# Setup order of an eight-core attention block: matrices in 16 pieces, position tables between units

### Which function is being tuned?

```
def conv_block(x):                       # x: 4 x 96 x 256 x 256, normalised over channels
    V, QK = conv1x1(x, Wv, bv), conv1x1(x, Wqk, bqk)
    q, k, v = windows_of(roll(concat(QK, V)))            # 8x8 windows
    attn = (q * SCALE) @ k.T
    bias = relu(REL @ Wm1 + bm1) @ Wm2 + bm2             # REL: relative positions
    out  = softmax(attn + bias + MASK) @ v
    conv = depthwise5x5(reflect_pad(V), Wdw) + bdw
    return conv1x1(conv + unroll(out), Wp, bp)

x = x + conv_block(channel_norm(x))
x = x + qlinear(relu(qlinear(token_norm(x), W1, b1)), W2, b2)
```

### Which lines change?

ScalarE no longer issues the eight loads of matrices before its first computation: each of its first 16 rounds over units issues two loads, of six channels of `conv_own` and of `conv_halo`. SyncE loads the small position tables right behind unit 0, the weights two at a time behind each of units 4 to 9, and `wv` ahead of units 2 and 3. TensorE makes the position tables' second product in eight parts behind units' values and the bias at unit 12; ScalarE stores that product in round 11; VectorE makes the constants after unit 15 instead of unit 3. GpSimd zeroes only the paddings of `v_own`.

```diff
--- before.py
+++ after.py
@@ -42,6 +42,7 @@
 CHUNK = 24
 XIN_RING, XN_RING, T_RING = 4, 3, 7
 LAG = 2
+BIAS_AT, PIECE = 12, 6
 STEPS = UN + LAG + 4
 VH = HD + 1
 
@@ -313,18 +314,20 @@
                 sp.dma_start(flat(xin[u % XIN_RING]), xr[band * UNITS + u]).then_inc(s_xin[u % XIN_RING], 16)
 
             load_x(0, 0, False)
-            sp.dma_start(ident_s[:], ident).then_inc(s_ident, 16)
-            sp.dma_start(win[C:C + 1, :, :].rearrange("p b k -> p (b k)"), ones).then_inc(s_ones, 16)
             for dst, src in [(rel_s, rel), (wm1_s, wm1), (wm2_s, wm2), (bm2_s, bm2), (ones_s, ones[:, 0:128])]:
                 sp.dma_start(dst, src).then_inc(s_positions, 16)
-            for u in range(1, XIN_RING):
+            sp.dma_start(ident_s[:], ident).then_inc(s_ident, 16)
+            load_x(0, 1, False)
+            sp.dma_start(win[C:C + 1, :, :].rearrange("p b k -> p (b k)"), ones).then_inc(s_ones, 16)
+            sp.dma_start(wv_s[:], wv).then_inc(s_wv, 16)
+            for u in range(2, XIN_RING):
                 load_x(0, u, False)
-            loads = [(wv_s, wv), (pick_s, pick), (masks_s, masks), (w1_f, w1), (w2_f, w2), (b2_f, b2), (cols[:, 3:6], b1),
+            loads = [(pick_s, pick), (masks_s, masks), (w1_f, w1), (w2_f, w2), (b2_f, b2), (cols[:, 3:6], b1),
                      (wqk_s, wqk), (wva_s, wva), (wp_s, wp), (cols[0:C, 1:2], bdw), (cols[:, 12:16], edges)]
-            for n, (dst, src) in enumerate(loads):
-                sp.dma_start(dst if isinstance(dst, bass.AP) else dst[:], src).then_inc(s_wv if n == 0 else s_weights, 16)
             for u in range(XIN_RING, UNITS):
                 load_x(0, u, False)
+                for dst, src in loads[2 * (u - XIN_RING):2 * (u - XIN_RING) + 2]:
+                    sp.dma_start(dst if isinstance(dst, bass.AP) else dst[:], src).then_inc(s_weights, 16)
             sp.wait_ge(s_setup_done, 1)
 
             def body(band, wrap, nxt):
@@ -389,32 +392,42 @@
                     pe.wait_ge(s_ve, u - 2)
                 values(u, u % 3)
 
-            pe.wait_ge(s_positions, 16 * 5)
-            for k in range(2):
-                mm(ps[:, k, 0:225], wm1_s[:, 128 * k:128 * k + 128], rel_s, start=True, stop=True).then_inc(s_hid, 1)
-            for i in range(WS):
-                o = ps[0:120, 2, 3 * i:3 * i + 3]
+            def positions():
+
+                pe.wait_ge(s_positions, 16 * 5)
                 for k in range(2):
-                    if i == 0:
-                        pe.wait_ge(s_hid_e, k + 1)
+                    mm(ps[:, 3 + k, 0:225], wm1_s[:, 128 * k:128 * k + 128], rel_s, start=True, stop=True).then_inc(s_hid, 1)
+
+            def near(i):
+
+                o = ps[0:120, 7, 3 * i:3 * i + 3]
+                for k in range(2):
+                    pe.wait_ge(s_hid_e, k + 1)
                     mm(o, hid[:, k, 15 * (7 - i):15 * (15 - i)], wm2_s[:, k, :], start=(k == 0), stop=False)
-                last = mm(o, ones_s[:, 0:120], bm2_s, start=False, stop=True)
-            last.then_inc(s_near, 1)
+                mm(o, ones_s[:, 0:120], bm2_s, start=False, stop=True).then_inc(s_near, 1)
+
+            def bias():
+
+                pe.wait_ge(s_near_e, 1)
+                pe.wait_ge(s_weights, 16 * 11)
+                for half in range(2):
+                    for j in range(WS):
+                        last = mm(ps[64 * half:64 * half + 64, 3, 24 * j:24 * j + 24], pick_s[:, half, j, :], near_s,
+                                  start=True, stop=True)
+                last.then_inc(s_bias, 1)
+
+            positions()
             pe.wait_ge(s_ident, 16)
-            for u in range(3):
-                first_turn(u)
-            pe.wait_ge(s_near_e, 1)
-            pe.wait_ge(s_weights, 16 * 11)
-            for half in range(2):
-                for j in range(WS):
-                    last = mm(ps[64 * half:64 * half + 64, 3, 24 * j:24 * j + 24], pick_s[:, half, j, :], near_s,
-                              start=True, stop=True)
-            last.then_inc(s_bias, 1)
+            first_turn(0)
+            first_turn(1)
             pe.wait_ge(s_wv, 16)
-            first_values(0)
-            for u in range(3, UNITS):
+            for u in range(2, UNITS):
                 first_turn(u)
                 first_values(u - 2)
+                if u < 2 + WS:
+                    near(u - 2)
+                if u == BIAS_AT:
+                    bias()
             for u in range(UNITS - 2, UNITS):
                 first_values(u)
             pe.wait_ge(s_setup_done, 1)
@@ -475,7 +488,7 @@
                                       stop=(k == n - 1))
                     last.then_inc(s_cv, 1)
 
-                pe.wait_ge(s_mats, 16 * 8)
+                pe.wait_ge(s_mats, 16 * 2 * C // PIECE)
                 for g in range(len(groups) + OPEN):
                     if g < len(groups):
                         from_own(g)
@@ -659,15 +672,9 @@
                         last = put(head, 2 + row, 0, n - head)
                 last.then_inc(s_ve, 1)
 
-            for c in range(0, C, CHUNK):
-                act.dma_start(conv_own[:, c:c + CHUNK, :], own[:, c:c + CHUNK, :]).then_inc(s_mats, 16)
-            for c in range(0, C, CHUNK):
-                act.dma_start(conv_halo[:, c:c + CHUNK, :], halo[:, c:c + CHUNK, :]).then_inc(s_mats, 16)
-            for k in range(2):
-                act.wait_ge(s_hid, k + 1)
-                nc.scalar.activation(hid[:, k, :], ps[:, k, 0:225], ACT.Relu).then_inc(s_hid_e, 1)
-            act.wait_ge(s_near, 1)
-            copy(near_s, ps[0:120, 2, 0:24]).then_inc(s_near_e, 1)
+            for part in range(2):
+                act.wait_ge(s_hid, part + 1)
+                nc.scalar.activation(hid[:, part, :], ps[:, 3 + part, 0:225], ACT.Relu).then_inc(s_hid_e, 1)
             act.wait_ge(s_ones, 16)
             act.wait_ge(s_zeros, 1)
             for k in range(UNITS + 3):
@@ -677,6 +684,13 @@
                     store_x(k - 2, turn_bank(k - 2))
                 if k >= 3:
                     store_values(k - 3, (k - 3) % 3)
+                c, n = PIECE * k, PIECE
+                if c < C:
+                    act.dma_start(conv_own[:, c:c + n, :], own[:, c:c + n, :]).then_inc(s_mats, 16)
+                    act.dma_start(conv_halo[:, c:c + n, :], halo[:, c:c + n, :]).then_inc(s_mats, 16)
+                if k == BIAS_AT - 1:
+                    act.wait_ge(s_near, WS)
+                    copy(near_s, ps[0:120, 7, 0:24]).then_inc(s_near_e, 1)
 
             def body(band, wrap, nxt):
                 act.wait_ge(s_ve, units_of(wrap))
@@ -845,7 +859,7 @@
 
             for u in range(UNITS):
                 unit(u)
-                if u == 3:
+                if u == BIAS_AT + 3:
                     constants()
                     dve.sem_inc(s_setup_done, 1)
             for tile in finish(UNITS - 1):
@@ -953,7 +967,9 @@
                 pool.wait_ge(s_stat, count)
                 gp.tensor_tensor(small[:, k, 2, lo:hi], small[:, k, 1, lo:hi], power[:, lo:hi], ALU.pow).then_inc(s_rl, 1)
 
-            gp.memset(v_own[:], 0.0)
+            gp.memset(v_own[:, 0:PAD], 0.0)
+            gp.memset(view(v_own, PAD + ROW - 1, 128, (ROW, WROWS + 2)), 0.0)
+            gp.memset(v_own[:, PAD + (WROWS + 2) * ROW:], 0.0)
             gp.memset(v_all, 0.0)
             gp.memset(h16_all, 0.0).then_inc(s_zeros, 1)
             for u in range(UNITS):
```

### What did one profiled run look like?

The page is one execution under the profiler, slowest core; times in us unless marked ns, Lnnn a source line. Parts: engine busy times, 40 slices in busy tenths (PEclk is TensorE's granted clock), DMA queues, the critical chain, the costliest instruction groups (busy, mean ns, idle before and its releaser), DMA issues. The chain is left out here.

```text
span 999.2 us, 34774 instructions; the slowest of 8 cores (982.7 to 999.2 us)
## 1 busy us (share of the span) xinstructions
PE 823.3 (82%) x13965; PEld 635.9 (64%) x13965; DVE 691.1 (69%) x2417; ACT 594.7 (60%) x1220; POOL 586.0 (59%) x515
## 2 busy tenths in 40 slices
PE   0678888999976888999977988999977797789984
PEld 0566766677754766677755866677755585667762
DVE  0276168999975157999986167899977025478887
ACT  0158037889854046889864046889854103679984
POOL 4133025788885024788886025788887100479998
PEclk9999989999987879999996988999986687999996
DMA  9622611112112711122121611112113360001111
GB/s 270 190 80 65 137 50 42 51 57 73 59 63 64 118 49 50 34 73 68 55 65 57 134 53 41 45 62 74 54 61 95 53 113 23 18 18 53 54 50 55
DMA packets 45860, 70.63 MB, mean 71 GB/s; under 512 B 6976, under 2 KB 44552, under 8 KB 45184
## 3 DMA queue, kind: packets, MB, share of 16 engines
q1 hardware_dynamic: 39073, 51.82, 18.6%
q10 hardware_dynamic: 6624, 16.54, 6.3%
HBM read 41.55 MB, written 12.58 MB: 54 GB/s over the span
## 5 line engine op out<-in xcount | busy, mean ns | idle before, releaser
L616 ACT ACTIVATE kept<-ps 64x256 f32<-64x256 f32 (+3 forms) x384 | 188.0, 490 | 198.2 <-issue 117.9
L616 ACT ACTIVATE area<-ps 128x384 f32<-128x384 f32 (+4 forms) x449 | 221.1, 552 | 132.3 <-PE ps L606 50.6
L954 POOL TENSOR_TENSOR small<-small,power 128x4 f32<-128x4 f32 (+3 forms) x109 | 143.7, 1318 | 94.1 <-DVE small L775 91.3
L984 POOL TENSOR_TENSOR area<-area 128x768 f32<-128x768 f32 x64 | 94.1, 1470 | 89.7 <-DVE area L896 89.3
L781 DVE TENSOR_SCALAR area<-kept,meanvar,small 128x96 f32<-128x96 f32 x315 | 139.1, 496 | 0.3 <-issue 0.3
L860 DVE COPY v_own<-ps 128x476 f32<-128x476 f32 (+2 forms) x58 | 37.9, 657 | 135.3 <-PE ps L473 135.3
L374 PE MATMUL ps<-wv_s,win 97*64 97x96 f32 x1428 | 94.8, 282 | 32.9 <-ACT win L616 28.5
L939 DVE TENSOR_SCALAR area<-area,cols 128x512 f16<-128x512 f16 x192 | 111.6, 634 | 0.2
L1007 POOL CAST area<-area 128x1536 fp8e5<-128x1536 f16 x64 | 96.7, 1511 | 24.8 <-DVE area L939 24.7
L374 PEld LDWEIGHTS ps<-wv_s,win 97*64 97x64 f32 x1428 | 77.2, 159 | 52.2 <-issue 32.6
L889 DVE TENSOR_TENSOR area<-ps,table 128x384 f32<-128x384 f32 x144 | 66.1, 504 | 55.7 <-PE ps L441 53.4
(11 more groups left out here) (73 smaller groups left out, 1587.8 us busy)
## 6 DMA issues: line engine op xcount, KB each, us to landing
kept<-in_xr SPq DMA_DIRECT2D x93, 192.0 KB, 2.5
area<-in_xw SPq DMA_DIRECT2D x64, 192.0 KB, 2.5
out<-area SPq DMA_DIRECT2D x64, 192.0 KB, 1.9
conv_own<-in_own ACTq DMA_DIRECT2D x4, 1536.0 KB, 17.7
area<-v_own SPq DMA_DIRECT2D x40, 102.0 KB
area<-v_own ACTq DMA_DIRECT2D x40, 102.0 KB
conv_halo<-in_halo ACTq DMA_DIRECT2D x4, 768.0 KB, 29.5
area<-v_own SPq DMA_DIRECT2D x60, 25.5 KB
```

Source lines behind the costliest of these rows:

```text
L616: return nc.scalar.activation(o, i, ACT.Copy, scale=scale)
L954: gp.tensor_tensor(small[:, k, 2, lo:hi], small[:, k, 1, lo:hi], power[:, lo:hi], ALU.pow).then_inc(s_rl, 1)
L984: gp.tensor_tensor(pp, pp, rowmax.unsqueeze(2).broadcast_to([128, 12, 64]), ALU.subtract).then_inc(s_sub, 1)
```

### What were the times without the change?

| what | before |
|---|---|
| time, median of 3 runs | 994.25 us (992.25 to 996.39) |
| time of the profiled execution | 1001.02 us |
| its span on the slowest core, core 0 | 999.2 us (other cores 982.7 to 990.3) |
| mean granted TensorE clock of core 0 | 0.910 |
| PE busy | 823.3 us (82%) |
| DVE busy | 691.1 us (69%) |
| ACT busy | 594.7 us (60%) |
| POOL busy | 586.0 us (59%) |
| DMA, mean | 71 GB/s, 70.63 MB |

### What was expected?

The prediction took matrices' loads to bound the setup's first 35 us, then ScalarE its rounds; 9 + 16 x 3.26 + 6 x 1.94 + 3 + 2 gave 78 us instead of 99.3, 21 less, taken as 25: 969 us, range 959 to 980.

### What happened to the run time?

The kernel now needs 1.6% less time.

The changed kernel took 980.0 us (median of 4 runs, 976.53 to 980.93) beside 995.32 us for the kernel before in the same runs: a ratio of 0.9844, 95% interval 0.9809 to 0.9879. That is 15.3 us faster, 11 us above the forecast time and right on the upper bound of its range.

The account below looks back on a forecast made before the run.

Parts of the forecast that it names:

- the first round: Setup, once unit 0 and the tables land first: the first round estimated at 8 to 10 us, 9 in the sum.
- The sum: Setup end: 9 + 16 x 3.26 + 6 x 1.94 + 3 is 76 us, 78 with constants, instead of 99.3.
- the tail: End of the setup, behind the last rounds: 3 us for the pipeline's tail.
- half of the issuing might hide: Sixteen rounds with issues: if half the issuing hides behind running activations, 32 us less instead of 21; 25 us taken.
- ScalarE bounds the rounds: Setup rounds: ScalarE, busy 17.93 of 20 us, sets them; 1.94 us each, 3.26 us with a pair of issues.
- the way to slower: Setup: units starve beside the matrices, 16 rounds take 5.2 us each, setup ends at 107 us, kernel about 1002; slower 0.02.
- the DMA engines are not the limit: 242 GB/s, under 317: Setup rounds: matrices' 9.4 MB over 52 us are 181 GB/s, with the units' 61 GB/s some 242, under 317.
- The constants among the units: Setup: VectorE now makes the constants among the units, adding 2 us to the sum.

### Why was the prediction right in its direction and too large in its size?

The main cause of the gain is the one forecast: 9.4 MB of matrices no longer fill the DMA engines before the first units. The kernel before with this alone changed, the matrices in 16 pieces issued round by round, took 985.9 us, a ratio of 0.9891 (0.9855 to 0.9926); the changed kernel with the eight loads put back in front took 1000.1 us, a ratio of 1.0058 (1.0025 to 1.0091). By the end of the setup the pieces alone bring 11.8 of the 15.2 us. (A unit is up to four tiles of 128 pixels. A round is ScalarE's pass for one unit: it scales the unit, stores earlier ones and, in the first sixteen rounds, issues a pair of loads.) Also right: the first round was to start at 8 to 10 us and did at 9.2 to 10.1 us; the convolution and the bands were to stay as they are, and the span behind the setup was 889.7 us before and 891.4 us after.

The forecast said 969 us and the kernel took 980.0 us. That this lies in the range, which ended at 980 us, is luck: the four runs took 976.5 to 980.9 us, and the mechanism of the rounds was wrong. The forecast saving was 25 us, the setup's was 15.2 us, and the difference can be told term by term:

- The sum itself gave a setup end of 78 us; it was 82.3 us on the mean of the cores. 4.3 us. On core 5, the latest with 85.9 us, the first round was 0.7 us later than summed, the sixteen rounds with issues, the constants among them, took 57.9 us and not 54.2, the six behind them 2.44 us each and not 1.94, so 3.0 us more, and the tail 0.6 us more.
- The end before was taken from core 0, 99.3 us, the latest of the eight; the mean was 97.4 us. 1.9 us. A core's trace is one of eight, and their setups ended from 95.3 to 99.4 us.
- The sum's 21 us were then raised to 25 us, as half of the issuing might hide. Some 4 us that no row carried.

The remaining 1 us of the 11 is the kernel before, which took 995.3 us beside the change, not 994.25.

The step of the sum that failed is "ScalarE bounds the rounds". Sixteen rounds with a pair of issues were to take 3.26 us each: 1.94 us as before and 1.32 us of issuing. Core 5's took 3.62 us each (9.71 to 67.65 us). The size is near by luck, the reason is another. A pair of issues mostly costs 0.8 us and not 1.32 (0.83 to 1.01 us on the mean, by core), and with twice as many issues for the same bytes a round with a part of the positions' product (the position tables' second product, which the change put between the units in eight parts) still took 3.88 us; only in the shorter rounds behind did the added issues cost time, some 2 us. On core 5 the first seven rounds took 4.05 us each, longest where the units were late (TensorE was idle for 9.4 of the 30 us from 10 to 40 us). From some 40 us on TensorE, busy there for 39.8 of 40 us, set the rounds: at its slower level the transposes and values of a unit take 2.50 us, and with a part of the positions' product 3.88 us. This reading rests on the trace; the run that left that product out shortened these rounds, but brought only 2.4 us of setup, since late units and the constants took its place. The row on which the step rested, ScalarE busy for 17.93 of 20 us, came from a stretch in which TensorE was at its faster level (sixteen products in 0.88 us, not 1.55). The 1.94 us per round were a mean over both levels, and an earlier setup lies more in the slower one.

Two smaller slips: TensorE and ScalarE were said to do nothing for the first 35 us, but TensorE worked from 27.8 us on, at the positions' product, and for all of 30 to 40 us; and the way to slower, with rounds of 5.2 us, ends at 109 us by the sum's own terms, as the 107 us leave out the 2 us of the constants.

The step "the DMA engines are not the limit: 242 GB/s, under 317" was right as a mean and wrong where it counts. The first rounds carry no values, so ScalarE issued three pairs by 16.5 us; from 10 to 30 us the engines were busy for 0.89 of the time, and VectorE waited 23.0 us for units by 60 us. With the matrices issued six rounds later it waited 16.9 us. But the setup then ended only 1.7 us earlier, since TensorE's work at the slower level filled the time from 20 to 50 us almost without a gap. Late units and a slow TensorE overlap: splitting the loads with 97 rows gave 0.7 us of setup, moving the matrices 1.7 us, leaving out the positions' product 2.4 us, and none of the three can be told apart from the changed kernel by its interval.

The constants among the units were put at 2 us. The round in question took 65.41 - 59.71 = 5.7 us on core 5 where its neighbours take 2.5, so about 3 us; but there it is the bias, 3.15 us of TensorE's work at the slower level, that ScalarE waited for, and no row of this round shows the constants on VectorE holding it up.

The way to slower that the forecast named, units starving beside the matrices, did happen, in a weaker form: the longest single wait was 4.8 to 7.7 us, by core, not 17.5 us, and core 5's rounds took 3.6 us, not 5.2 us.

What stays open: what the setup would take with all of these bounds taken away at once, and why TensorE's level rises on one core at 54 us and on another at 82 us in the same program. Neither was tried.

### What carries over to other kernels?

A large load that is needed late should not be issued ahead of small ones that are needed first; cut into pieces and issued by the rounds of the work itself it costs the issuing engine little (mostly 0.8 us a pair here), but look at the first rounds, where little slows the issuing down (three pairs within 7 us). Before a mean time per round is carried to another place in the program, compare the duration of one shape of product in both places: TensorE's level may differ, and with it the engine that sets the round. When several bounds lie close together, the price of each one alone tells little of what is left: here three removals gave 0.7 to 2.4 us of setup each, none of them clear of the scatter.

### What did the runs show of the hardware?

TensorE's two levels, as we read the durations, do not show in the granted clock of these windows, which reads 1.00 at 374 ns and at 252 ns per product of the same shape; and a TensorE that the profile shows as busy for 39.8 of 40 us stayed at the slower level for all of them. In the changed kernel the level fell again on three cores, each time behind a wait of TensorE of 1.8 to 2.4 us, and with the positions' product left out on all eight, behind waits of 1.4 to 3.5 us. Forty-eight transposes added from unit 10 on cost 0.9 us of setup in all, with the level first rising at 51 to 57 us over the cores; whether the added work brought this is not shown, as it rose at 46 to 56 us in the kernel with the positions' product left out.

With the weights loaded ahead of the units, the DMA engines moved 17 to 25 GB/s for some 6 us, a sixteenth of the 317 GB/s that they reached in the kernel before; the loads of 97 rows (36 to 73 KB) are the ones that fit this. The issue right behind such a load held SyncE's queue for 2.5 to 5.2 us in the changed kernel; with each of them in two, 96 rows and one, these holds were gone (at most 1.2 us).
